# Cross-attention stages scheduled with one order per engine, four accumulator slots and late moments for the last block

**Profile.** One profiled execution on the slowest core, in us unless ns is written; L12 is line 12 of the kernel. 1 busy time (PEld: TensorE's weight loads), 2 busy tenths in 40 slices (PEclk: granted clock), 3 DMA queues, 4 the chain that ended last, 5 costly groups with the idle time before them and its releaser, 6 DMA issues. The chain is left out here.

```text
span 1015.5 us, 18126 instructions
## 1 busy us (share of the span) xinstructions
PE 894.6 (88%) x6574; PEld 550.3 (54%) x6582; DVE 687.0 (68%) x2324; ACT 371.9 (37%) x750; POOL 45.6 (4%) x50
## 2 busy tenths in 40 slices
PE   3799997898689999995599999997999999679996
PEld 2567765786344444444347777785434334435565
DVE  6469668253777687758744556566787768758987
ACT  2232332222133433343375433442244444323555
POOL 0120111110000000000100000003000000000000
PEclk9999999899798999896699999997999999789999
DMA  7810000000000000000000000000000000000001
GB/s 246 296 60 2 2 1 1 1 1 0 1 1 2 1 2 2 1 1 1 0 1 1 1 2 1 2 1 2 1 2 1 2 1 2 1 1 1 1 22 63
DMA packets 12231, 18.47 MB, mean 18 GB/s; under 512 B 2672, under 2 KB 8560, under 8 KB 11760
## 3 DMA queue, kind: packets, MB, share of 16 engines
q1 hardware_dynamic: 12144, 17.32, 4.8%
HBM read 15.22 MB, written 2.10 MB: 17 GB/s over the span
## 5 line engine op out<-in xcount | busy, mean ns | idle before, releaser
L1156 ACT ACTIVATE xa_w<-xa_ps 103x1024 f32<-103x1024 f32 (+1 forms) x96 | 93.0, 1021 | 154.2 <-PE xa_ps L1106 84.8
L1075 PE MATMUL xa_ps<-xa_kb,xa_qt 32*128 32x308 f32 x512 | 86.4, 500 | 9.8 <-DVE xa_mx L945 5.6
L932 DVE TENSOR_SCALAR xa_pen<-xa_ps 128x616 bf16<-128x616 f32 x64 | 50.9, 796 | 42.9 <-PE xa_ps L1075 42.9
L945 DVE CUSTOM_DVE_ANT_0 xa_junk<-xa_ps,xa_far 128x154 bf16<-128x154 f32 x256 | 62.6, 315 | 16.3 <-PE xa_ps L1075 16.3
L1857 PE MATMUL bn_ps<-bn_hs,diag 128*128 128x512 f32 x128 | 63.1, 617 | 5.3 <-DVE bn_hs L1790 5.3
L945 DVE CUSTOM_DVE_ANT_0 xa_junk<-xa_ps,xa_pen 128x154 bf16<-128x154 f32 x256 | 66.1, 314 | 2.2
L1090 PE MATMUL xa_ps<-xa_qt,xa_kb 32*103 32x512 f32 (+1 forms) x384 | 55.5, 647 | 11.6 <-DVE xa_mx L945 9.6
L1075 PEld LDWEIGHTS xa_ps<-xa_kb,xa_qt 32*128 32x128 f32 x512 | 35.1, 194 | 45.4 <-issue 16.0
L1120 PE MATMUL xa_ps<-xa_w,xa_vb 103*32 103x512 f32 (+1 forms) x384 | 53.7, 633 | 0.0
L1120 PE MATMUL xa_ps<-xa_w,w_den_rows 103*32 103x512 f32 (+1 forms) x384 | 52.3, 618 | 0.0
L988 DVE TENSOR_TENSOR xa_w<-xa_w,xa_cap 103x1024 f32<-103x1024 f32 (+1 forms) x32 | 37.7, 1219 | 19.5 <-ACT xa_w L1156 19.4
(11 more groups left out here) (269 smaller groups left out, 1794.0 us busy)
## 6 DMA issues: line engine op xcount, KB each, us to landing
x_res<-in_x SPq DMA_DIRECT2D x4, 512.0 KB, 5.3
w_bw<-in_bw SPq DMA_DIRECT2D x2, 1024.0 KB, 11.2
out_x<-x_res SPq DMA_DIRECT2D x4, 512.0 KB, 2.9
w_w<-in_w SPq DMA_DIRECT2D x2, 512.0 KB, 6.2
w_decay<-in_decay SPq DMA_DIRECT2D x1, 1024.0 KB, 8.2
w_ctx<-in_ctx SPq DMA_DIRECT2D x1, 616.0 KB, 5.8
w_x_wq<-in_x_wq SPq DMA_DIRECT2D x2, 256.0 KB, 3.6
w_x_wk<-in_x_wk SPq DMA_DIRECT2D x2, 256.0 KB, 3.8
```

What stands on the lines that cost most here:

```text
L932: nc.vector.tensor_scalar(pen[u % 3][:, m * 2 * PAIR:(m + 1) * 2 * PAIR].rearrange("p (g k) -> p g k", g=2), ps[:, at:at + 2, 0:PAIR], 0.0 ...
L945: ins = nc.vector.tensor_tensor_reduce(junk[:, at * CTX:(at + 1) * CTX], ps[:, bank("M", m // 2, u, m % 2) + h // 2, off:off + CTX], mask, ...
L1075: ins = nc.tensor.matmul(ps[:, bank(st, n, u, h) + g, 0:PAIR], qt[i % 2][r, kk * BLK + n * P:kk * BLK + (n + 1) * P], kb[b][kk][r, :], sta ...
L1156: nc.scalar.activation(w[n][0:MT[n], h * 2 * BLK:(h + 1) * 2 * BLK].rearrange("p (g n) -> p g n", g=2), ps[0:MT[n], at:at + 2, :], ACT.Exp ...
```

**Timings so far.**

- time, median of 3: 1015.16 us (1014.43 to 1017.69)
- the profiled execution: 1017.4 us, span 1015.5 us
- PE busy: 894.6 us (88%)
- DVE busy: 687.0 us (68%)
- ACT busy: 371.9 us (37%)
- mean granted clock of PE: 0.937
- first cross-attention: from about 244 to 467 us of the span
- second cross-attention: from about 690 to 883 us of the span

**Computes.**

```python
def _L0_xattn_ref(q, k, v, w_q, w_k, w_v, w_o):      # 16 heads of 16, 154 context rows
    scores = jnp.einsum('bhqd,bhkd->bhqk', hq, hk) / dk ** 0.5
    mask = scores == PAD                              # a score of exactly 0 is masked
    scores = jnp.where(mask, neg, scores)
    attn_w = jnp.where(mask, PAD, jax.nn.softmax(scores, axis=-1))
    attn = jnp.einsum('bhqk,bhkd->bhqd', attn_w, hv)
    return jnp.einsum('bsd,de->bse', concat, w_o)
...
x = x + _L0_attn_ref(_layernorm(x, axis=-1), ...)                      # retention and FFN
x = x + _L0_xattn_ref(_layernorm(x, axis=-1), ctx_1024, ctx_1024, ...)
x = x + _L0_ffn_ref(_layernorm(x, axis=-1), L0_ffn_rhs)                # int8 product
x = x + _L1_attn_ref(_layernorm(x, axis=-1), ...)                      # gated linear attention
x = x + _L1_xattn_ref(_layernorm(x, axis=-1), ctx_1024, ctx_1024, ..., mask_SxS2_bk0)
x = x + _L1_ffn_ref(_layernorm(x, axis=-1), ...)                       # ternary FFN with a depthwise convolution
```

**Change tried.**

- Each engine gets its own order of the steps (`XA_BODY`), written as one body per block with offsets in blocks; it is laid out for j from -4 to 7 and what falls outside the blocks is left out.
- M is now a step of one half (it was a pair), each placed by itself in the order.
- W holds its two banks as a slot of the ring, from W0 until N has read them, and the ring has four slots instead of three plus the fixed pair. A unit's three W stand one after another (V or M may stand between them).
- Five exponential buffers in rotation instead of three fixed ones.
- The moments of the last block are made in the following stage: on DVE (`last_moments`) and ACT (`last_rstd`) behind its first steps. This concerns all five borders from the first FFN on.
- In the last stage the quantisation of block 3 is split into two parts at different turns, behind the convolution steps; block 2 is quantised wholly in the cross-attention. In the int8 stage block 3 is quantised between other blocks.

```diff
+def last_moments(nc, R, dve, own, made):
+
+    for s in range(SUB):
+        ins = nc.vector.bn_stats(R.st[:, 6 * s:6 * s + 6], R.x[:, tokens(NB - 1, s)])
+    ins.then_inc(own, 1)
+    dve.wait_ge(own, 1)
+    for s in range(SUB):
+        ins = nc.vector.bn_aggr(R.mv[:, 2 * ((NB - 1) * SUB + s):2 * ((NB - 1) * SUB + s) + 2], R.st[:, 6 * s:6 * s + 6])
+    ins.then_inc(made, 1)
+    dve.wait_ge(made, 1)
+
+
+def last_rstd(nc, R, act, made, logs, rstd_made):
+    rstd = R.rstd[:, (NB - 1) * SUB:NB * SUB]
+    act.wait_ge(made, 1)
+    nc.scalar.activation(rstd, variances(R, NB - 1, NB), ACT.Ln, bias=R.eps[:, 0:1]).then_inc(logs, 1)
+    act.wait_ge(logs, 1)
+    nc.scalar.activation(rstd, rstd, ACT.Exp, scale=-0.5).then_inc(rstd_made, 1)
...
-XA_FIRST = ("x K X Q x1 M0 M1 M2 V0 M3 p X1 P m0 V1".split(), "x K X V0 Q x1 M0 M1 X1 M2 M3 m0 p V1 P".split())
-XA_UNIT = (("M1 W2 N x T0 M2 Q T1 M3 W0 T2 p m0 W1 P".split(), "X M1 W2 T0 M2 N O S T1 M3 W0 p T2 m0 r W1 P".split()),
-           ("M1 W2 x T0 N Q T1 M2 M3 m0 p W0 T2 P W1".split(), "M1 O X M2 S T0 W2 N T1 M3 p T2 r W0 P m0 W1".split()))
...
+XA_BODY = (
+    {
+        "PE": "V0.1+1 M1.0+1 W0.0+0 W0.1+0 W0.2+0 M1.1+1 T1.2+0 P0.0+1 M1.2+1 M1.3+1 M1.4+1 W1.0+0 W1.1+0 W1.2+0 M1.5+1 Q0.0+2 T0.0+1 M1.6+1 "
+              "M1.7+1 O0.0+0 T0.1+1 M0.0+2 X0.0+3 P1.0+1 M0.1+2 M0.2+2 T0.2+1 V0.0+3 M0.3+2 M0.4+2 T1.0+1 M0.5+2 T1.1+1 M0.6+2 M0.7+2",
+        "ACT": "r0.0-1 N0.0+0 T1.2+0 P0.0+1 N1.0+0 Q0.0+2 T0.0+1 "
+               "T0.1+1 X0.0+3 P1.0+1 T0.2+1 T1.0+1 T1.1+1",
+        "DVE": "M1.1+2 N0.0+1 M1.2+2 M1.3+2 M1.4+2 M1.5+2 N1.0+1 x0.0+4 M1.6+2 M1.7+2 p1.0+2 O0.0+1 M0.0+3 "
+               "M0.1+3 M0.2+3 M0.3+3 M0.4+3 M0.5+3 V0.0+4 S0.0+1 M0.6+3 V0.1+3 M0.7+3 M1.0+3 p0.0+3",
+    },
+    {
+        "PE": "P0.0-1 M1.5-1 M1.6-1 T0.0-1 M1.7-1 M0.0+0 M0.1+0 X0.0+1 M0.2+0 M0.3+0 O0.0-2 M0.4+0 V0.0+1 T0.1-1 T0.2-1 M0.5+0 M0.6+0 P1.0-1 "
+              "M0.7+0 T1.0-1 T1.1-1 T1.2-1 W0.0-1 W0.1-1 M1.0+0 M1.1+0 W0.2-1 W1.0-1 W1.1-1 V0.1+0 W1.2-1 M1.2+0 M1.3+0 Q0.0+1 M1.4+0",
...
-        w = [sb(f"w{j}", 4 * BLK) for j in range(3)]
+        w = [sb(f"w{j}", 4 * BLK) for j in range(5)]
...
         def bank(st, n, u, h=0):
-            return (0, 2, 6)[slot[st, n, u, h] % 3]
+            return slot[st, n, u, h] % 4 * 2
 
         def wait_free(pe, st, n, u, h=0):
-            before = slot[st, n, u, h] - 3
+            before = slot[st, n, u, h] - 4
...
-                    pe.wait_ge(v_saved, B)
+                    pe.wait_ge(v_saved, b + 1)
                     if n == 0:
-                        pe.wait_ge(o_saved, u)
+                        wait_free(pe, st, n, u)
...
 BN_HEAD = {
     "PE": "A0 B0 A1 B1 K0",
-    "ACT": "a0 b0 a1 b1",
-    "DVE": "z2 l0",
+    "ACT": "a0 p0 b0 a1 b1",
+    "DVE": "p0 l0",
 }
 BN_BODY = {
...
-    "DVE": "z@1+3 d1-2 e1-1 d0-2 e0-1 m-6 v-10 l@3+1",
+    "DVE": "d1-2 e1-1 d0-2 e0-1 m-6 v-10 l@3+1 y@1+3 z@3+3",
 }
```

More of the change, by code:

```diff
@@ L46 @@
 FIRST_DMAS = 16 * len(FIRST)
-MIDDLE = ("x0_wq", "x0_wk", "x0_wv", "x0_wo", "rhs", "rhs_t")
-EARLY = ("group_mean", "ob", "ob_col", "shift_rows", "gn1", "vw", "qw", "kw", "ow", "col_parity", "decay", "k_decay", "q_decay", "chunk_decay", "same_head",
+MIDDLE = ("x0_wq", "x0_wk", "x0_wv", "x0_wo")
+EARLY = ("rhs", "rhs_t", "group_mean", "ob", "ob_col", "shift_rows", "gn1", "vw", "qw", "kw", "ow", "col_parity", "decay", "k_decay", "q_decay", "chunk_decay", "same_head",
          "b2", "gn2", "w1", "b1", "w2")
@@ L736, in _ @@
                     nc.vector.tensor_tensor(R.x[:, tokens(i, 2 * h, 2)], ps[:, OUT + h, :], R.x[:, tokens(i, 2 * h, 2)], ALU.add).then_inc(x_done, 1)
-                    if h == 1:
+                    if h == 1 and i < NB - 1:
                         dve.wait_ge(x_done, i * 2 + 2)
@@ L787, in _ @@
             nc.scalar.preload_act_table_set("natural_log_exp_and_others")
-            act.wait_ge(moments_ready, NB)
-            block_rstd(nc, R, act, logs_ready, 0, NB)
+            act.wait_ge(moments_ready, NB - 1)
+            block_rstd(nc, R, act, logs_ready, 0, NB - 1)
 ROW0 = (0, MT[0], MT[0] + MT[1])
@@ L803, in xattn_schedule @@
[L803 to L839, removed]
@@ new lines, with xattn_order @@
+XA_BODY = (
+    {
[6 rows of a table added]
+    },
+    {
[6 rows of a table added]
+    },
+)
+XA_ROUND = (
+    (("N1.0.1", "y0"), ("S0.0.2", "z0"), ("S0.0.2", "y1"), ("S0.0.2", "z1"), ("S0.0.2", "y2"), ("S0.0.2", "z2")),
+    (("M1.0.3", "y0"), ("M1.6.3", "z0"), ("T1.0.3", "y1"), ("T1.0.3", "z1"), ("N0.0.3", "y2"), ("N1.0.3", "z2")),
+)
+def xattn_order(layer, engine):
+    order = [("K", 0, 0)] if engine == "PE" else []
+    for j in range(-NB, 2 * NB):
+        for item in XA_BODY[layer][engine].split():
+            st, half, n, i = item[0], int(item[1]), int(item[3]), j + int(item[4:])
+            if not 0 <= i < NB or (st == "V" and i > 0) or (st in "Sr" and i == NB - 1):
+                continue
+            order.append((st, i if st in "XQOxSr" else n, 2 * i + half))
+            if (engine, st, i) == ("DVE", "x", 0):
+                order += [("K", 0, 0), ("c", 0, 0)]
+            if (engine, st, i) == ("ACT", "X", 0):
+                order.append(("c", 0, 0))
+            if engine == "DVE":
+                order += [(add[0], int(add[1]), 2 * i + half) for behind, add in XA_ROUND[layer] if behind == f"{st}{half}.{n}.{i}"]
+    return order
@@ L879, in xattn_stage @@
         ps = ctx.enter_context(nc.psum_tensor(L + "ps", [P, 8, 512], F32))
-        NUM, DEN = 4, 5
         W = R.t
@@ L900, in xattn_stage @@
         slot, reader = {}, []
-        for st, n, u in xattn_schedule(layer):
+        for st, n, u in xattn_order(layer, "PE"):
             if st == "T":
                 uses = [((st, n, u, h), (e_ready, u * 6 + n * 2 + h + 1)) for h in range(2)]
[L904 to L908, removed]
-            else:
-                uses = []
+            elif st == "W" and n > 0:
+                uses = []
+            else:
+                uses = [((st, n, u, 0), {"X": (xt_saved, n + 1), "Q": (q_saved, n + 1), "O": (x_done, n + 1), "P": (mt_saved, u + 1), "K": (k_saved, 1),
+                                         "V": (v_saved, n + 1), "M": (max_made, u * 8 + n + 1), "W": (o_saved, u + 1)}[st])]
             for key, by in uses:
@@ L930, in zeros @@
                     dve.wait_ge(t_ready, (u - 2) * 6)
-                at = bank("M", m // 2, u, m % 2)
+                at = bank("M", m, u)
                 nc.vector.tensor_scalar(pen[u % 3][:, m * 2 * PAIR:(m + 1) * 2 * PAIR].rearrange("p (g k) -> p g k", g=2), ps[:, at:at + 2, 0:PAIR],
@@ L950, in _ @@
             nc.vector.memset(parts[:, :], 0.0).then_inc(cleared, 1)
-            for st, n, u in xattn_schedule(layer):
+            for st, n, u in xattn_order(layer, "DVE"):
                 i, kk = u // KD, u % KD
-                if st == "x":
+                if st == "c":
+                    last_moments(nc, R, dve, late_own, late_made)
+                elif st == "x":
                     dve.wait_ge(turned, n)
+                    if n == NB - 1:
+                        dve.wait_ge(late_rstd, 1)
                     normalise(nc, R, dve, n, xn, xn_ready)
@@ L975, in _ @@
                         dve.wait_ge(mask_ready, 1)
[L976 to L980, removed]
+                    dve.wait_ge(sc_ready, u * 8 + n + 1)
+                    if zero_mask:
+                        zeros(u, n)
+                    maximum(u, n)
                 elif st == "T" and n in cut:
@@ L1070, in _ @@
                     pe.wait_ge(k_saved, 1)
[L1071 to L1077, removed]
+                    wait_free(pe, st, n, u)
+                    s, h = n // 2, n % 2
+                    for g in range(2):
+                        r = slice(32 * (2 * h + g), 32 * (2 * h + g) + 32)
+                        ins = nc.tensor.matmul(ps[:, bank(st, n, u) + g, 0:PAIR], qt[i % 2][r, kk * BLK + s * P:kk * BLK + (s + 1) * P],
+                                               kb[b][kk][r, :], start=True, stop=True)
+                    ins.then_inc(sc_ready, 1)
                 elif st == "P":
@@ L1119, in _ @@
                             lhsT = vb[b][0:MT[n], c:c + 32] if part == 0 else W["den_rows"][0:MT[n], n * 32:(n + 1) * 32]
-                            ins = nc.tensor.matmul(ps[32 * g:32 * g + 32, NUM + part, :], lhsT, w[n][0:MT[n], g * BLK:(g + 1) * BLK],
+                            ins = nc.tensor.matmul(ps[32 * g:32 * g + 32, bank(st, 0, u) + part, :], lhsT, w[(u * 3 + n) % 5][0:MT[n], g * BLK:(g + 1) * BLK],
                                                    start=(n == 0), stop=(n == 2))
@@ L1134, in _ @@
             nc.scalar.preload_act_table_set("natural_log_exp_and_others")
-            for st, n, u in xattn_schedule(layer):
+            for st, n, u in xattn_order(layer, "ACT"):
                 i, kk = u // KD, u % KD
                 at = bank(st, n, u) if (st, n, u, 0) in slot else 0
-                if st == "X":
```

(59 more changed lines are left out.)

24 lines of the change are left out of this document (12 added, 12 removed), and 8 rows, old and new, of tables (GLA_HEAD, XA_BODY).

**After the run.** The edit saved 4.2% of the run time.

The kernel after takes 972.3 us (971.3 to 974.5), before 1015.2 us on the same chip: the ratio is 0.9576, 95% interval 0.9553 to 0.9599. It is faster by 43 us. The profiled executions have spans of 970.0 and 1015.5 us.

The account below looks back on a forecast made before the run. The prediction took TensorE to bound both cross-attentions. M halves 17, visible idle time 3, heads 4, borders 6 and last stage 4 us sum to 34 us, giving 981 us, range 962 to 1003 us.

Parts of the forecast that it names:

- M halves: Both cross-attentions: four slots and placed M halves return up to 0.7 us per pair, 28 us, counted as 17 us.
- visible idle time: Middles of both cross-attentions: of about 13 us in which TensorE is visibly idle, 3 us come back.
- the heads: Starts of both cross-attentions: fewer VectorE steps between the maxima give 2 us in each layer, 4 us.
- the borders: Five stage borders: the last block's moments move into the next stage's waits, 1.3 us each, 6 us.
- the last stage: Last stage: the first convolution waits 5.29 us behind a quantisation; 4 us of it go.
- the usual case: Ring of three: an M pair usually takes 1.52 us, its second half's slot held until the preceding T's exponential is done.
- The reason given for the gain: Cross-attentions: some five neighbouring M pairs per block use other array rows, up to 0.7 us back per pair.
- paid there, as forecast: Border into the int8 stage: moved moments fill no waits there, because VectorE bounds that stage.
- The other side: Cross-attentions: orders misfit real durations, TensorE waits, its clock falls, 5 us lost per block in eight blocks: 1041 us; slower 0.07.

**Why the prediction was right, and where its steps missed.**

The forecast was 981 us, 34 us less than before; the kernel takes 972.3 us, 43 us less, inside the range of 962 to 1003 us. Its sum was 17 us for M halves, 3 for visible idle time, 4 for the heads, 6 for the borders, 4 for the last stage.

**The main cause.** In a cross-attention TensorE fills accumulator slots that ScalarE's exponentials and VectorE's maxima have to empty again. In the old kernel it stood behind these readers, partly where the profile calls it busy: in 25 of the 52 pairs of M (two halves of scores, for the maxima) in the middles, the second half waited for the exponential of the T ahead (scores for the exponentials). With an order per engine and four slots these waits became fewer. Within the middles (of a cross-attention, from its first T to its last output product) the waits of M's weight loads fell from 22.0 us in 44 to 14.4 us in 28, and T's visible waits from 9.2 to 3.7 us. Of the 43 us, some 29 are the attentions' and 14 the late moments and the last stage (this part alone: 1001.7 us). In the profiled executions the middles and the heads ahead of them gave 27.9 us: M 12.3, W (the weighted sums) 9.2, visible idle time 3.7 us. With orders, buffers and late moments of the new kernel as they are but one wait more, so that no more than three slots beside W's are in flight, the kernel took 1064.5 us, 92 us more. So the new orders need the room in the ring: with less of it they are 50 us slower than the old kernel. That run does not show what the room alone gives. The old orders with four slots were not run, and five exponential buffers instead of three were not tried by themselves; they stood in the slow kernel too, so they are not enough.

**M halves, 17 us forecast, 12.3 us measured** (84.9 to 72.6 us over heads and middles; 13.8 us in the middles alone, from which five halves moved to the heads). The 1.52 us of a pair were read rightly as a wait on the ring. That this is the usual case held in the first attention, where 18 of 26 pairs wait for the exponential; in the second, 10 of 26 pairs already took 0.80 us. The reason given for the gain, that halves would run on other rows of the array at the same time, was wrong as a step: with that made impossible for M pairs, the new kernel lost 7.7 us and the old one about 10 us, and M still took 84.3 us in the one and 95.3 us in the other, 11.0 us less after the change. What came back is mainly waiting, 7.6 us of it in M's weight loads. Two halves on the same rows need 1.30 us without the wait and 1.52 us with it, and a half that stood alone after the change cost 0.72 us, no more than in a waiting pair. The Trainium skill, page "TensorE: Matmul & The Clock Gate", section "The mechanism", says that matmuls on different row groups overlap. The trace agrees (four instructions of each half in 0.80 us together, 1.30 us on the same rows), but a half that waits for its bank has nothing to overlap with.

**Visible idle time, 3 us forecast, 2.1 us measured** in the two middles (16.9 to 14.8 us). T's waits fell by 5.5 us, but new ones came, 3.2 us at P and 1.3 us more at M. Halving the width of the maxima shows the lower dependence on VectorE from the other side: it takes 12.3 us from the old middles and 4.2 us from the new ones.

**The terms left out: W and the clock.** W's share fell by 9.2 us, which the forecast did not have. Part is that W steps now follow one another, every 0.86 us a group against 0.97 us before a step of another kind; part is the clock. In the old kernel with shorter maxima, where hardly a W ran at the low clock, W's share was 88.9 us, so about 4 us of the 9.2 (93.8 to 84.6) are the order and 5 us the clock. The old middles have granted clocks of 0.95 and 0.98, the new ones 1.00 and 0.99. The old first attention fell to the low level (1.2 of 2.4 GHz) at about 310 and 423 us of its span, each time at an idle stretch of 1.33 us in which TensorE waited for maxima. The stretch is not enough by itself: in the kernel with the old orders and late moments the first of them was there and the clock stayed. That middle took 2.6 us less, for 6.8 us less at the low level. The old middles stood there for 23.8 us (17.0 and 6.8), the new ones for 3.4 us; at 2.6 us for 6.8, an estimate, the clock is about 8 of the attentions' 29 us, and at most 10 us if all array time not granted is counted. With one wait more in the new kernel the clock of the middles fell to 0.85 and 0.81, which is up to 30 and 35 us not granted (0.15 x 198.8, 0.19 x 184.5), against 92 us lost. No run held the clock fixed, so the division stays an estimate. The Trainium skill, page "TensorE: Matmul & The Clock Gate", section "A second HAM failure mode: psum-queue depth-cycling", describes a kernel whose clock swung between its two levels because of short idle stretches between groups of matmuls, as it cycled through PSUM banks. The trace agrees in kind: the two falls above came at such stretches, and the run with more waits on the ring has the lower clock.

**Heads, 4 us forecast, none measured.** They grew by 1.6 and 2.7 us. The query product of the next block, 3.6 us, and two and three M halves moved into them. In the first attention TensorE still waits for the end of the first unit's maxima, 4.6 us in one wait against 3.1 us before; in the second a wait of 2.0 us for the normalised x came in: VectorE takes 4.04 us for it in both kernels, but the key product ahead of it now runs at the full clock and is done in 2.33 us instead of 4.44. Head and middle together fell by 17.1 and 10.8 us, 27.9 us against 24 forecast. That this sum came out close is partly luck: M and the heads fell short of the forecast by 4.7 and 4 us, and W brought 9.2 us that were not in it.

**Borders and last stage, 6 + 4 us forecast, 14 us measured.** The gap before the first attention went from 3.69 to 1.05 us. The tails before the next stage lost 2.5 and 3.1 us. The int8 stage, which VectorE bounds, gained 0.4 us: the moments moved into it and were paid there, as forecast. The last stage lost 6.2 us. Its wait of 5.29 us at the first convolution fell to 0.40 us, but a new one of 2.1 us came ahead of it. ScalarE now makes the late moments and loads an activation table (1.28 us) between the two parts of the quantised x that TensorE needs; before, both came ahead of the stage. The granted clock of the stage rose from 0.95 to 0.99, a term that the forecast left out here too.

**The other side.** The way named for a slower kernel, orders that do not fit, waits and a falling clock, was real for a ring with too little room: it is what the new orders showed with one wait more, at 1064.5 us.

**What to carry to other kernels.**

Where PSUM banks go round in a ring, look at the waits of the weight loads, not only at the idle time of the matmuls: a group whose second part waits for a slot looks busy from end to end, and its duration at two places (here 0.80 and 1.52 us) gives it away. Where the wait is an instruction of its own, the profile can put a weight load's wait down to "issue", so an empty row of waits is no proof that they are gone: here 14.4 of 22.0 us were still there. Give the fixed order and the number of slots together and judge them together; an order made for four slots was 50 us slower than the order it replaced once one more wait took the room away. Work at a stage border that only the last block needs can be moved behind the first steps of the next stage if its engine waits there, and gains next to nothing where that engine is the limit (0.4 us in the int8 stage).

**What the runs showed of the hardware.**

- Two M halves on the same rows of the array take 1.30 us, on different rows 0.80 us, and 1.52 us when the second has to wait for its bank and starts 0.73 us after the first.
- An M half in front of the score matmuls of a T runs beside them and costs 0.53 us there, against 0.72 us by itself.
- The same idle stretch of 1.33 us at the same step was followed by the low clock in one execution and not in another; 6.8 us less at the low clock went with 2.6 us less time.
- With one ring wait more, idle time in the middles rose from 14.8 to 41.9 us, in single waits at T of at most 1.8 us. The granted clock there fell from 1.00 and 0.99 to 0.85 and 0.81, a group of eight W matmuls took 1.94 us at the low level instead of 1.04, and the kernel lost 92 us.
